# Fewer DMA transposes near weight loads, two rotation tables, and row statistics two tiles ahead

### What is the reference?

```python
x = x + attn(layernorm(x), wq, wk, wv, wo)
x = x + ffn(layernorm(x), w_gate, w_up, w_down)

def attn(x, wq, wk, wv, wo):
    xq, xk, xv = heads(x @ wq.T), heads(x @ wk.T), heads(x @ wv.T)
    xq, xk = rope(xq, cos, sin), rope(xk, cos, sin)
    probs = softmax(einsum("bqhd,bkhd->bhqk", xq, xk) / sqrt(128))
    return einsum("bhqk,bkhd->bqhd", probs, xv).reshape(b, s, d) @ wo.T

def ffn(x, w_gate, w_up, w_down):
    h = silu(x @ w_gate) * (x @ w_up)
    return sparsify_2to4(h) @ w_down      # the 2 largest of 4 by magnitude
```

### What was edited?

There are three parts. A list LOADS says before which block of which pass each weight is loaded (the loads themselves are those of before), and around each of them, from one beat before it can start to five after, no chunk is transposed by DMA; the same holds for the first ten beats and for eleven around the last tile of the first output rows. These chunks are transposed by TensorE and copied by ScalarE. The table has two buffers, used in turn in the first pass, and the one for the next block but one is loaded when a block's last K or Q tile is rotated. In the first pass VectorE takes the statistics of tile j + 2 instead of j + 1 after the rows of tile j are turned, and GpSimd's program follows.

```diff
+LOADS = {(1, 2): ("K", 5), (1, 3): ("V", 5), (1, 4): ("Q", 5), (1, 5): ("K", 6), (1, 6): ("V", 6), (1, 7): ("Q", 6),
+         (2, 0): ("O", 1), (2, 2): ("O", 4), (2, 4): ("Q", 7), (2, 5): ("K", 7), (2, 6): ("V", 7), (2, 7): ("O", 5),
+         (3, 1): ("O", 6), (3, 3): ("O", 7), (3, 6): ("O", 0), (4, 1): ("O", 2), (4, 3): ("O", 3)}
...
-        self.by_dma = [n % 4 in DMA_TURN for n in range(NB)]
+        quiet = [True] * NB
+        for n in range(10):
+            quiet[n] = False
+        for (g, pos), (kind, p) in LOADS.items():
+            prior = WO_PRIOR[p] if kind == "O" else W_PRIOR[kind, p]
+            first = max(self.beat_of[self.block_first[g * NBLK + pos]], self.beat_of.get(self.unit_last[prior], 0))
+            for n in range(first - 1, first + 6):
+                quiet[n] = False
+        first = self.beat_of[self.wo_tile[0, 3]]
+        for n in range(first - 1, first + 10):
+            quiet[n] = False
+        self.by_dma = [n % 4 in DMA_TURN and quiet[n] for n in range(NB)]
...
-        self.tab = at("tab", 1024, F32, r0 + 12288)
+        self.tab = [at(f"tab{i}", 1024, F32, r0 + 12288 + 4096 * i) for i in range(2)]
...
+def table_of(gb):
+    if gb < NBLK:
+        return gb % 2, gb // 2 + 1
+    return 0, NBLK // 2 + gb - NBLK + 1
 
 
...
             if k == 3:
                 stats(4)
+                stats(5)
             if k in spots:
                 j = spots[k]
                 put_rows(j)
-                if j + 1 < NT:
-                    stats(j + 1)
+                if j + 2 < NT:
+                    stats(j + 2)
...
     def load_tab(gb):
-        if gb >= 1:
-            sp.wait_ge(s.v_kq, PL.pairs_done[PL.kq_last[gb - 1]])
+        half, nth = table_of(gb)
+        if nth >= 2:
+            sp.wait_ge(s.v_kq, PL.pairs_done[PL.kq_last[gb - (2 if gb < NBLK else 1)]])
         b = ORDER[gb // NBLK][gb % NBLK]
-        sp.dma_start(out=m.tab[:, :].rearrange("p (z c) -> p z c", z=2),
-                     in_=d.tab[:, :, b * 512:(b + 1) * 512]).then_inc(s.tab_ld, 16)
+        sp.dma_start(out=m.tab[half][:, :].rearrange("p (z c) -> p z c", z=2),
+                     in_=d.tab[:, :, b * 512:(b + 1) * 512]).then_inc(s.tab_ld[half], 16)
...
     for j in range(4, 8):
         load_x(j)
+    load_tab(1)
     load_x(8)
...
             if j in PL.pairs_done:
                 store_kq(j)
-                if j == PL.kq_last[PL.tiles[j].gb]:
-                    load_tab(PL.tiles[j].gb + 1)
+                if j == PL.kq_last[PL.tiles[j].gb] and PL.tiles[j].gb + 2 < NBLK:
+                    load_tab(PL.tiles[j].gb + 2)
+                if j == PL.kq_last[NBLK - 1]:
+                    load_tab(NBLK)
             if j in PL.v_group:
                 store_v(j)
...
     row_stats(4)
+    row_stats(5)
     for b in range(NBLK - 1):
         for i in range(4):
-            if 4 * (b + 1) + i + 1 < NT:
-                row_stats(4 * (b + 1) + i + 1)
+            if 4 * (b + 1) + i + 2 < NT:
+                row_stats(4 * (b + 1) + i + 2)
```

More of the change, by code:

```diff
@@ L35 @@
 Tile = collections.namedtuple("Tile", "g gb b kind prs part mm")
+W_SLOT = {("K", 0): 0, ("K", 1): 1, ("K", 2): 2, ("V", 0): 6, ("V", 1): 7, ("V", 2): 3,
[4 rows of a table added]
+W_PRIOR = {("Q", 3): ("K", 0), ("Q", 4): ("K", 1), ("V", 3): ("Q", 0), ("V", 4): ("Q", 1),
+           ("K", 5): ("V", 0), ("V", 5): ("V", 1), ("Q", 5): ("Q", 2), ("K", 6): ("K", 2), ("V", 6): ("V", 2),
+           ("Q", 6): ("Q", 3), ("K", 7): ("K", 3), ("V", 7): ("K", 4), ("Q", 7): ("Q", 5)}
+W_TURN = {}
+for _u in W_SLOT:
+    W_TURN[_u] = W_TURN.get(W_PRIOR.get(_u), 0) + 1
+WO_PRIOR = {0: ("Q", 6), 1: ("Q", 4), 2: ("K", 6), 3: ("V", 6), 4: ("V", 3), 5: ("V", 4), 6: ("K", 5), 7: ("V", 5)}
+LOADS = {(1, 2): ("K", 5), (1, 3): ("V", 5), (1, 4): ("Q", 5), (1, 5): ("K", 6), (1, 6): ("V", 6), (1, 7): ("Q", 6),
+         (2, 0): ("O", 1), (2, 2): ("O", 4), (2, 4): ("Q", 7), (2, 5): ("K", 7), (2, 6): ("V", 7), (2, 7): ("O", 5),
+         (3, 1): ("O", 6), (3, 3): ("O", 7), (3, 6): ("O", 0), (4, 1): ("O", 2), (4, 3): ("O", 3)}
 class Plan:
@@ L207 @@
 PL = Plan()
-W_SLOT = {("K", 0): 0, ("K", 1): 1, ("K", 2): 2, ("V", 0): 6, ("V", 1): 7, ("V", 2): 3,
[4 rows of a table removed]
[L214 to L220, removed]
 SEQ = [(0, 0), (1, 0), (0, 1), (1, 1)] + [(e, rh) for e in range(2, NIC) for rh in range(2)]
@@ L319, in __init__ @@
         self.x_ld = many("x_ld", 4)
-        self.tab_ld = one("tab_ld")
+        self.tab_ld = many("tab_ld", 2)
         self.ln_st = many("ln_st", 2)
@@ L641, in rotate @@
         ps = m.bf[PL.bank[k]][:, :]
-        co, si = m.tab[:, 0:512], m.tab[:, 512:1024]
+        half, nth = table_of(gb)
+        co, si = m.tab[half][:, 0:512], m.tab[half][:, 512:1024]
         if t.part == 0:
             if gb not in tables:
-                v.wait_ge(s.tab_ld, 16 * (gb + 1))
+                v.wait_ge(s.tab_ld[half], 16 * nth)
                 tables.add(gb)
@@ L1195, in pool_program @@
         load_w(*u)
[L1196 to L1210, removed]
+    for (p, pos), (kind, i) in LOADS.items():
+        at_block(p * NBLK + pos)
+        if kind == "O":
+            load_wo(i)
+        else:
+            load_w(kind, i)
     g.wait_ge(s.p_tile, PL.wo_tile[0, 3] + 1)
```

### What does the profiler show before the change?

One profiled execution on the slowest core, in us unless ns is written; L12 is line 12 of the kernel. 1 busy time (PEld: TensorE's weight loads), 2 busy tenths in 40 slices (PEclk: granted clock), 3 DMA queues, 4 the chain that ended last, 5 costly groups with the idle time before them and its releaser, 6 DMA issues.

```text
span 3279.3 us, 59936 instructions; the slowest of 8 cores (3251.4 to 3279.3 us)
## 1 busy us (share of the span) xinstructions
PE 3141.7 (96%) x21248; PEld 1747.9 (53%) x21248; DVE 1794.1 (55%) x3308; ACT 1371.5 (42%) x2054; POOL 164.8 (5%) x349
## 2 busy tenths in 40 slices
PE   5799999999799999999988989999999999999999
PEld 2355555566456667676665544444444444444444
DVE  4555558887588878887787743434353535300000
ACT  3233147767477767676676642222222222100000
POOL 1111000000000000000000000000000000000000
PEclk9899999999899999999999999999999999999999
DMA  9767454556657777558545325444444444556654
GB/s 235 205 209 218 109 134 110 126 120 144 97 101 174 175 171 185 153 137 203 157 103 134 113 72 85 77 76 75 76 77 77 78 78 77 103 85 121 129 104 95
DMA packets 277681, 409.73 MB, mean 125 GB/s; under 512 B 163728, under 2 KB 200592, under 8 KB 263056
## 3 DMA queue, kind: packets, MB, share of 16 engines
q1 hardware_dynamic: 245136, 271.67, 31.2%
q0 software_dynamic: 32256, 134.23, 24.9%
HBM read 431.52 MB, written 74.97 MB: 154 GB/s over the span
## 4 chain that ended last, share of the span: by engine, by line
PE 86%; DMA 4%; DVE 4%; issue 3%; ACT 3%; POOL 0%; SPq 0%; DVEq 0%; ACTq 0%; POOLq 0%
PE psf L577 27%; PE psf L607 13%; PE psf L423 13%; PE psf L545 6%; PE psf L430 6%; PE psf L439 6%; PE pss L514 5%; PE psb L528 4%; PE psf L452 3%; DMA PTd<-P 2%; ACT PT L885 1%; DVE bnst L627 1%; DMA wreg<-wv 1%; PE psb L391 1%; DVE negm L758 1%
## 5 line engine op out<-in xcount | busy, mean ns | idle before, releaser
L577 PE MATMUL psf<-lnT,ring 128*128 128x512 bf16 x4096 | 887.2, 380 | 1.5 <-ACT lnT L858 1.5
L758 DVE TENSOR_REDUCE negm<-pss 128x1 f32<-128x1024 f32 x512 | 624.3, 1221 | 210.8 <-PE pss L514 207.7
L894 ACT ACTIVATE P<-pss,negm 128x1024 bf16<-128x1024 f32 x512 | 569.8, 1113 | 308.8 <-DVE negm L758 265.9
L577 PEld LDWEIGHTS psf<-lnT,ring 128*128 128x128 bf16 x4096 | 401.3, 98 | 486.6 <-issue 5.5
L423 PE MATMUL psf<-lnT,wreg 128*128 128x512 bf16 x2560 | 604.0, 381 | 1.7 <-ACT lnT L837 1.4
L885 ACT ACTIVATE PT<-psb 128x1024 bf16<-128x1024 bf16 x384 | 392.1, 1021 | 145.5 <-PE psb L528 142.1
L607 PE MATMUL psf<-ring,hT 128*128 128x512 bf16 x2048 | 442.2, 379 | 0.0
L423 PEld LDWEIGHTS psf<-lnT,wreg 128*128 128x128 bf16 x2560 | 240.8, 98 | 242.9 <-issue 9.6
L514 PE MATMUL pss<-K,Q 128*128 128x512 bf16 x1024 | 305.6, 380 | 39.5 <-ACT P L894 38.4
L607 PEld LDWEIGHTS psf<-ring,hT 128*128 128x128 bf16 x2048 | 200.4, 98 | 241.6
L780 DVE TENSOR_TENSOR mag<-mag,psf 128x512 f32<-128x512 f32 x128 | 87.8, 686 | 379.1 <-PE psf L577 379.1
(11 more groups left out here) (78 smaller groups left out, 2218.3 us busy)
## 6 DMA issues: line engine op xcount, KB each, us to landing
lnT<-s_ln SPq DMA_DIRECT2D x24, 2048.0 KB, 10.1
xin<-x SPq DMA_DIRECT2D x32, 1024.0 KB, 9.7
ring<-wg POOLq DMA_DIRECT2D x64, 512.0 KB, 5.1
ring<-wu POOLq DMA_DIRECT2D x64, 512.0 KB, 5.1
ring<-wd POOLq DMA_DIRECT2D x64, 512.0 KB, 5.7
tab<-tab SPq DMA_DIRECT2D x40, 512.0 KB, 5.2
s_ln<-lnT SPq DMA_DIRECT2D x8, 2048.0 KB, 13.2
s_k<-kq SPq DMA_DIRECT2D x64, 256.0 KB, 4.3
```

The costliest lines, as they stand in the source:

```text
L577: i = pe.matmul(m.bf[acc][:, :], m.ring[k % RING][:, hc * 128:(hc + 1) * 128], m.lnT[rh][:, hc * 512:(hc + 1) * 512], start=(hc == 0), sto ...
L758: v.tensor_reduce(m.negm[u % 4][:, c:c + 1], m.bs[n % 2][:, :], AX.X, ALU.max, negate=True).then_inc(s.v_max, 1)
L894: a.activation(out=m.P[n % 4][:, :], in_=m.bs[n % 2][:, :], func=AF.Exp, bias=m.negm[u % 4][:, c:c + 1], scale=1.0, accum_out=m.lsum[u % 4 ...
```

### What were the times without the change?

| what | value |
|---|---|
| time, median of 3 runs | 3289.0 us |
| the profiled execution: its time, span | 3281.54 us, 3279.3 us |
| spans of the 8 cores | 3251.4 to 3279.3 us |
| TensorE busy | 3141.7 us, 96% |
| VectorE busy | 1794.1 us, 55% |
| ScalarE busy | 1371.5 us, 42% |
| GpSimd busy | 164.8 us, 5% |
| chain that ended last | TensorE 86%, DMA 4%, VectorE 4%, ScalarE 3% |

### What was expected?

TensorE was taken to bound both places, starved of normalised rows in the first pass and nearly full in attention. Terms of -28 - 26 + 17 = -37 us took 3289 to 3252 us, range 3228 to 3278 us.

### Faster or slower?

Change in run time: -0.65%.

The time fell by 0.65%: the ratio to the kernel before is 0.9935, with a 95% interval of 0.9908 to 0.9962, some 21 us of 3287. The ratio leaves out executions in which a die ran at a lower clock, so it differs from that of the medians. The profiled executions fit: 3279.3 us for the slowest core before, 3263.9 us after.

What follows compares the result with a forecast made beforehand.

Steps and rivals of the forecast that it cites:

- a change under 2%: Whole kernel: time within 2% of before, chance 0.88; faster by over 2% 0.1, slower by over 2% 0.02.
- Both large terms: First pass and attention: 28 us back in the first, some 26 us in the second on the slowest core.
- The forecast that the windows would pay: Attention: no transposes near weight loads gives some 26 us back on the slowest core, against 17 us of TensorE work.
- about 26 us back from attention on the slowest core: Attention: TensorE's waits for P shrink with no transposes near weight loads, some 26 us, low clock after the gap included.
- The prediction's strongest doubt: Attention, in the slower case of 3298 us: long transposes come from stored and reloaded rows, K and V, and stay.
- 28 us from the first pass: First pass: second table and statistics two tiles ahead give back 25 of 27.5 us of waits, plus 3 us of clock.
- a first pass bound by its transfers: First pass, in the slower case of 3298 us: transfers bound it, so it gives back only 8 us.
- 17 us for the moved transposes: Attention, the price: some 34 of 128 transposes move to TensorE at 0.5 us each with evacuation waits, 17 us.

Runs made afterwards that it cites:

- the first-pass part alone: The changed kernel with the transposes as before (128 chunks by DMA), keeping two tables and statistics two tiles ahead; ratio 0.9943 (0.9913 to 0.9972) to the kernel before.

### Why was the prediction right in direction and range, and wrong in two terms?

The prediction was 3252 us, with a range of 3228 to 3278 and a chance of 0.88 for a change under 2%. Measured was a ratio of 0.9935 (0.9908 to 0.9962) to a kernel of 3287 us, which is 3266 us. The direction, the range and the forecast of a change under 2% hold. The gain was forecast as 37 us and is 21. Both large terms were too hopeful, by some 10 us in the first pass and some 12 in attention, and it is the width of the range, 50 us, that took both in. The forecast that the windows would pay was wrong.

**The main cause of the outcome.** The change shortens the first pass by 17.6 us in the mean of the cores (444.8 to 427.2 us to the first score), and its other part gives nothing. With the two tables and the early statistics alone the time was 0.9943 (0.9913 to 0.9972) of before; with the windows alone, the beats around each weight load in which no chunk is transposed by DMA, it was 1.0000 (0.9984 to 1.0016). The windows gave nothing because they miss the one transpose that matters. That of chunk 132 is issued 2.7 us ahead of a weight load, the window of that load begins with chunk 133, and the transpose took 32.41 us on the slowest core, where TensorE stood 21.1 us for it. With this chunk on TensorE too the longest wait on any core was 1.2 us and the time 0.9872 (0.9792 to 0.9951) of before.

**Wrong: about 26 us back from attention on the slowest core.** With no transposes near weight loads, the prediction had this much come back. It read the right transfer, 31.41 us with a wait of 20.1 us, and tied it to the weight load, but took it for granted that the windows cover it. The wait for P on the slowest core fell from 38.4 to 30.1 us, 8.3 us, and the longest single one stayed. The row of the trace before that it had used gives 810.70 us as the transpose's start; the weight load stood at 813.4 us in the same trace. A transfer that is already under way when the load begins needs a window that opens before it. Net of the price, attention on the slowest core was to be 9 us shorter and was 2.9 us longer.

**Right, but not the whole of it: the weight load draws the transpose out.** The prediction's strongest doubt, that rows and V and not weights might do it, was tested. With the load issued some 16 us behind the transpose instead of 2.7, and the rows, V and stores left in place, the transpose took 7.8 to 11.1 us on the eight cores, and TensorE's longest wait for P was 1.2 us. But the load isn't enough: in the kernel before it also stood 2.7 us behind the transpose on the four even cores, and there the transpose took 6.3 to 6.6 us. The Trainium skill, page DMA: Bandwidth & Descriptors, section Issuing engines are not separate DMA queues, says that transfers issued by different engines run on the same 16 DMA engines and interleave. The run agrees: a transpose issued by SyncE took at most 11.1 us with GpSimd's load out of its way, and up to 32.41 us with it right behind.

**Wrong in size: 28 us from the first pass.** The prediction counted on 25 of the 27.5 us that TensorE waited for normalised rows between 60 and 160 us, and 3 us of clock. The waits were read rightly, and the hole for the table is closed: TensorE had no work from 140 to 150 us before and is full there now. On the slowest core 12.3 of the 27.5 us were left. Two things made 28 into 17.6. First, the two parts overlap. The statistics alone bring the first score 10.2 us forward, the tables alone 12.3 us, both 17.9 us. Secondly, the transfers of the start seem to have been near their limit; this is read from the traces, and no run tested it. The DMA engines' share was 0.95 in the first 100 us before and after (core 0), and a tile of rows issued in 60 to 100 us landed in 14.5 us before and 24.8 us after (cores 1 and 2). VectorE, freed from one wait, stood 17.6 us for rows, and TensorE 12.3 us for the rows that came of it. The prediction had named this as a way to a slower outcome, a first pass bound by its transfers that gives back only 8 us; it held in part.

**About right: 17 us for the moved transposes.** The prediction priced 34 chunks moved from the DMA engines to TensorE at 0.5 us each; 37 moved. Two estimates lie on either side of the 17 us. TensorE's busy time in the transposes of P rose from 234.0 to 257.0 us, by 23.0. But attention took 1437.8 us in the mean of the four cores without the long wait before, and 1441.4 us in the mean of all eight with 38 chunks moved: 3.6 us more, while the waits for P fell by 9.6 us (18.8 to 9.2). That is 13.2 us gross. On a core that the long transpose doesn't hit, the windows don't pay for themselves; on one that it does hit, attention fell from 1461.4 to 1441.4 us once chunk 132 was among them. Which of the other 37 chunks earn their place was not tried, nor was chunk 132 moved alone. That others do matter on some cores shows where the windows were left out: one more transpose took 21.60 us near 1101 us with both parts of the first pass, and 28.3 us near 1107 us with the two tables alone, on the slowest core both times. With the windows no transpose but that of chunk 132 took over 15 us.

### What carries over to other kernels?

When a guard is put around a transfer, list what is already in flight at the moment it begins, and check the one event that made the worst wait against the guard's first beat; a guard that misses it may pay for no more than itself, as here (1.0000 of before). On a program whose time is that of the slowest core, read every core: the even and the odd ones differed by some 20 us here through one transfer, and the average says little. When a wait is removed where DMA engines are near 0.95 busy, expect the next wait to be for the transfers, and add up two fixes of one loop by less than their sum.

### What did the runs show of the hardware?

A DMA transpose of 256 KB and a weight load (1 MB written) can harm each other. The transpose takes 3.2 us in the median (changed kernel, core 2). With the load 2.7 us behind, beside rows, V and stores, it took from 6.3 us (kernel before, core 4) to 36.17 us (the first-pass part alone, core 1); with the load some 16 us behind, 7.8 to 11.1 us. The load took 11.8 us with the chunk on TensorE (core 6), 29.5 us beside the transpose in the changed kernel (core 2), and 9.9 us when it came 16.4 us later (core 0). While both are under way and slow, the DMA engines show busy and move little. Stretches of the changed kernel on core 2, and then with chunk 132 on TensorE, core 6 (the last three columns are granted clock, DMA share and GB/s; the share counts a packet's whole time where it starts, and so can pass 1):

```profile
800.00:810.00 10.00, 7.60 (x65) 4.38 (x62) 8.15 (x15) 3.45 (x6) 0.00 (x0) 1.00 1.31 83
810.00:820.00 10.00, 0.00 (x0) 0.00 (x0) 0.00 (x0) 0.00 (x0) 0.00 (x0) 0.52 0.99 75
820.00:830.00 10.00, 1.34 (x7) 0.59 (x8) 0.22 (x1) 2.69 (x4) 0.00 (x0) 0.50 0.81 97
```

```profile
800.00:810.00 10.00, 10.00 (x85) 6.00 (x83) 8.31 (x18) 7.91 (x12) 0.00 (x0) 1.00 0.98 259
810.00:820.00 10.00, 9.48 (x92) 6.16 (x91) 8.59 (x18) 7.08 (x13) 0.00 (x0) 1.00 0.17 56
```

A share near 1 with 75 GB/s is not bandwidth used up, as the same share carries 259 GB/s when no transpose is in flight. The Trainium skill, page Advanced Engine Details and Errata, section X-Bar Transpose (TRN2), says that transpose DMAs are as fast as regular ones. The trace agrees for the usual case: 3.2 us in the median for a transpose and for a store of K, both of 256 KB (changed kernel, core 2). In this stretch both kinds are slow, the transpose with 32.41 us and the load with 29.5.

Why some cores are hit and others not, and why the even cores were spared before and not all of them after, stays open; no run tested it. The distance to the load is the same on all. One thing that differs is the reload of 2 MB of rows that is issued some 4 us ahead of the transpose: in the kernel before it took 9.2 to 9.4 us on the spared cores and 11.8 to 19.5 us on the others. Whether that is a cause or the same harm seen again isn't shown.

In the same gap TensorE had no work from 810 to 820 us and 1.34 us of it in the next 10, and its granted clock fell to 0.52 and then 0.50, its level of 1.2 GHz. In the 10 us after, in which it was busy throughout, the clock was 0.78 (core 2, 830 to 840 us).
